# Fp4 feed-forward: the last chunk's middle values divided, rounded and scaled back in two halves

**Trace summary.** How to read it: one execution, slowest core, us unless ns; L and a number is a source line. 1 busy time by engine, 2 the same in 40 slices (tenths; PEclk the granted TensorE clock), 3 DMA queues, 4 the chain that set the end, 5 groups by cost and what they waited for, 6 DMA issues and landing times. The chain is left out here.

```text
span 3757.8 us, 61674 instructions
## 1 busy us (share of the span) xinstructions
PE 3150.6 (84%) x20415; PEld 1975.6 (53%) x20415; DVE 2525.3 (67%) x7057; ACT 1992.2 (53%) x2981; POOL 1128.5 (30%) x1154
## 2 busy tenths in 40 slices
PE   4759999786659967999999599687678885999899
PEld 2533333344548842222222488566666674887687
DVE  8888997676974468999995744543585345666565
ACT  1238988663214446999999144322332234663464
POOL 3355550112425631001010266246432651001000
PEclk8879999997959988999999599799888997999899
DMA  1034430000021131000000411411201113000100
GB/s 55 1 124 130 129 127 13 1 1 23 1 116 41 43 111 54 24 22 26 20 20 2 168 43 43 139 29 44 73 23 61 44 39 113 1 1 1 65 9 12
DMA packets 87167, 187.18 MB, mean 50 GB/s; under 512 B 23168, under 2 KB 41408, under 8 KB 83792
## 3 DMA queue, kind: packets, MB, share of 16 engines
q1 hardware_dynamic: 60048, 117.66, 9.3%
q0 software_dynamic: 26816, 65.58, 5.7%
HBM read 121.23 MB, written 61.34 MB: 49 GB/s over the span
## 5 line engine op out<-in xcount | busy, mean ns | idle before, releaser
L2473 ACT ACTIVATE core_pr<-core_two 128x1024 f32<-128x1024 f32 (+3 forms) x896 | 787.6, 935 | 49.9 <-PE core_two L2440 46.1
L2509 DVE TENSOR_REDUCE core_mx<-core_one 128x1 f32<-128x512 f32 x778 | 491.7, 684 | 21.6 <-PE core_one L2392 14.3
L2452 PE MATMUL core_ps_o<-core_pr,core_vals 128*32 128x512 f32 (+3 forms) x3584 | 434.6, 560 | 1.8 <-ACT core_oT L2484 1.5
L2392 PE MATMUL core_one<-arena,queries 64*128 64x512 bf16 (+3 forms) x1472 | 375.8, 363 | 28.2 <-PEq L62 18.4
L2440 PE MATMUL core_two<-queries,arena 64*128 64x512 bf16 (+3 forms) x1792 | 342.4, 360 | 9.4 <-ACT core_pr L2473 6.8
L2392 PEld LDWEIGHTS core_one<-arena,queries 64*128 64x128 bf16 x1472 | 113.1, 94 | 296.4 <-DVE core_mx L2509 131.8
L2326 POOL COPY core_vals<-arena 128x288 f32<-128x288 f32 x32 | 14.7, 459 | 689.0 <-PE core_ps_o L2452 689.0
L2503 DVE CUSTOM_DVE_ANT_0 core_junk<-core_one,core_over 128x512 bf16<-128x512 f32 (+4 forms) x334 | 202.2, 644 | 25.7 <-PE core_one L2392 21.0
L2440 PEld LDWEIGHTS core_two<-queries,arena 64*128 64x128 bf16 x1792 | 94.5, 94 | 201.9 <-ACT core_pr L2473 145.6
L2479 ACT ACTIVATE core_over<-core_two 128x1024 f32<-128x1024 f32 (+4 forms) x167 | 159.8, 958 | 56.7 <-PE core_two L2415 47.1
L413 POOL DMA_INDIRECT expert_out<-arena,moe_first_dest_index x142 | 139.5, 982 | 148.4 <-ACT arena L588 129.3
(11 more groups left out here) (612 smaller groups left out, 8117.4 us busy)
## 6 DMA issues: line engine op xcount, KB each, us to landing
arena<-expert_out SPq DMA_DIRECT2D x64, 256.0 KB, 3.5
expert_rows<-arena SPq DMA_DIRECT2D x13, 512.0 KB, 12.6
core_w_raw<-in_m_up POOLq DMA_DIRECT2D x25, 256.0 KB, 3.4
m_hi<-core_w_hi POOLq DMA_DIRECT2D x25, 256.0 KB, 2.4
m_lo<-core_w_lo POOLq DMA_DIRECT2D x25, 256.0 KB, 3.0
q_parts<-qkv_parts SPq DMA_DIRECT2D x16, 384.0 KB, 2.6
k_parts<-qkv_parts SPq DMA_DIRECT2D x16, 384.0 KB, 3.3
queries<-q_parts SPq DMA_DIRECT2D x64, 96.0 KB
```

The source lines that it names most:

```text
L2392: pe.matmul(one[bank[e]][:, 0:width], q_sb[rows, hq, pair, qt * P:(qt + 1) * P], k_sb[rows, hq, pair, kc * CW:kc * CW + width], start=True ...
L2452: mm = pe.matmul(ps_o[h * 32:(h + 1) * 32, off:CW], vals[:, hq % 2, j, h, :], pr[:, (n * N2 + k) % KEPT, h // 2, h % 2, off:CW], start=(j ...
L2473: a.activation(pr[:, step % KEPT, i, :, off:CW], two[spot[e] % 2][:, :, off:CW], ACT.Exp, scale=HD ** -0.5).then_inc(s_wide, 1)
L2509: v.tensor_reduce(at, scores, AX.X, ALU.max).then_inc(s_read, 1)
```

**Old kernel.**

- median of 3 runs: 3755.76 us (3753.72 to 3757.83)
- profiled execution, its own time: 3759.6 us
- span of its trace: 3757.8 us
- last chunk, first stage: L1446, L1447, L1448, L1449: 0.89, 0.89, 1.63, 1.62 us, from 169.34 to 174.47 us
- last chunk, first stage: L1461: 174.62 to 177.20 us
- last chunk, first stage: the four tiles' turning begins: 177.26, 178.62, 180.60, 182.52 us
- first stage: chunk 6's last product and its addition: PE until 172.55 us, L1655 at 174.51 for 0.69 us
- second stage: L1438, L1461 of the last chunk: from 1039.56 and 1047.53 us, 2.59 us each
- second stage: chunk 6's addition: 1047.42 us
- GpSimd multiply of 128x512, of 128x1408: 1.05 and 2.59 us

**Reference program.**

```python
def fp4_quant_dequant(x):
    shape = x.shape
    xb = x.reshape(shape[:-1] + (shape[-1] // BLOCK, BLOCK))
    scale = jnp.max(jnp.abs(xb), axis=-1, keepdims=True) / 6.0
    scale = jnp.maximum(scale, jnp.float32(1e-12))
    xn = xb / scale
    idx = jnp.searchsorted(_MID, jnp.abs(xn))
    q = _GRID[idx] * jnp.sign(xn) * scale
    return q.reshape(shape)

def fp4_linear(x, w):
    xq = fp4_quant_dequant(x)
    wq = fp4_quant_dequant(w)
    return jnp.einsum('bsk,nk->bsn', xq, wq)
...
# middle values: silu(fp4_linear(x, w_gate)) * fp4_linear(x, w_up), then fp4_linear(..., w_down)
```

**Change tried.** In chunks 0 to 6 nothing changes. In chunk 7, GpSimd divides two tiles and then the other two, each signalled by itself; VectorE rounds each half in the same four operations; GpSimd scales each half back; TensorE waits for the first half before tiles 0 and 1, for the second before tiles 2 and 3. VectorE's addition of chunk 6 stays behind both roundings.

```diff
+    def share(self, ap, i):
+        n = self.nb // 2 * (ap.shape[1] // self.nb)
+        return ap[:, i * n:(i + 1) * n]
+
+    def divide_half(self, p, src, r, i):
+        self.mv.wait(p, r, "inverse")
+        p.wait_ge(self.s_out, r + 1)
+        p.tensor_tensor(self.share(self.cut(self.v, P), i), self.share(src, i),
+                        self.share(self.inverse[:], i).unsqueeze(2).to_broadcast([P, self.nb // 2, BLOCK]), ALU.mult).then_inc(self.s_divided, 1)
+
+    def round_half(self, v, i):
+        a, b = self.share(self.v[:], i), self.share(self.magic[:], i)
+        v.wait_ge(self.s_divided, i + 1)
+        link = Chain(v, self.s_rounded)
+        link.start(4 * i)
+        link.then(v.tensor_scalar(b.bitcast(U32), a.bitcast(U32), EXPONENT, None, ALU.bitwise_and))
+        link.then(v.tensor_scalar(b, b, 1.0, FP4_MAGIC, ALU.max, ALU.mult))
+        link.then(v.scalar_tensor_tensor(a, a, BELOW, b, ALU.mult, ALU.add))
+        link.then(v.tensor_tensor(a, a, b, ALU.subtract))
+
+    def back_half(self, p, dst, i):
+        t = dst.shape[1]
+        p.wait_ge(self.s_rounded, 4 * (i + 1))
+        q = self.share(self.cut(self.v, P), i).rearrange("p (t b) k -> p t b k", t=t)
...
+        p.tensor_tensor(dst, q, scale, ALU.mult).then_inc(self.s_back, 1)
...
-                fh.round(v, c)
+                if c < last:
+                    fh.round(v, c)
+                else:
+                    fh.round_half(v, 0)
+                    fh.round_half(v, 1)
...
-                fh.divide(p, blocks(h[:, c % 2]), c)
-                h_back(c)
+                if c < last:
+                    fh.divide(p, blocks(h[:, c % 2]), c)
+                    h_back(c)
+                else:
+                    fh.divide_half(p, blocks(h[:, c % 2]), c, 0)
+                    fh.divide_half(p, blocks(h[:, c % 2]), c, 1)
+                    p.wait_ge(s_ht, c * CT + 2)
+                    for i in range(2):
+                        part = hq[:, i * CT // 2:(i + 1) * CT // 2, 0:FFN0]
+                        fh.back_half(p, part.rearrange("p t (b k) -> p t b k", k=BLOCK), i)
...
-                fh.wait_done(pe, c)
+                if c < last:
+                    fh.wait_done(pe, c)
                 for t in range(CT):
+                    if c == last:
+                        pe.wait_ge(fh.s_back, 2 * t // CT + 1)
```

More of the change, by code:

```diff
@@ L1406, in __init__ @@
         self.s_vec, self.s_pool, self.s_out = (st.sem(f"{name}_{n}") for n in ("vec", "pool", "out"))
+        self.s_divided, self.s_rounded, self.s_back = (st.sem(f"{name}_{n}") for n in ("divided", "rounded", "back"))
     def on(self, v):
@@ L1464, in wait_done @@
         eng.wait_ge(self.s_out, r + 2)
+    def share(self, ap, i):
[19 more added lines that the diff above has]
+        q = self.share(self.cut(self.v, P), i).rearrange("p (t b) k -> p t b k", t=t)
+        scale = self.share(self.scale[:], i).rearrange("p (t b) -> p t b", t=t).unsqueeze(3).to_broadcast([P, t, self.nb // 2 // t, BLOCK])
+        p.tensor_tensor(dst, q, scale, ALU.mult).then_inc(self.s_back, 1)
 FFN0_CUTS = [(0, P), (P, P), (2 * P, FFN0 - 2 * P)]
```

**Estimate beforehand.** The last chunk's chain was taken to bound each stage's end: GpSimd divides, VectorE rounds, GpSimd scales back, TensorE turns. Savings of 3.1 + 1.1 + about 0.3 = 4.5 us from 3755.76 gave 3751.3 us, range 3748.0 to 3754.5.

**Outcome.** New time over old: 0.9977, so close to no change.

The changed kernel took 3749.62 us, the median of 11 runs (3742.29 to 3758.24), against 3755.76 us of the kernel before in its 11 runs beside it (3753.72 to 3764.18). The ratio is 0.9977, with a 95% interval of 0.9967 to 0.9987: between 4.9 and 12.4 us less. The profiled execution took 3754.24 us, with a span of 3752.4 us against 3757.8.

What follows compares the result with a forecast made beforehand.

Steps and rivals of the forecast that it cites:

- The hold between VectorE and GpSimd: Last chunk: a VectorE tensor_scalar waits for a running GpSimd multiply, so the first half's mask ends near 169.7 us.
- The first stage: Last chunk of the first feed-forward stage: TensorE's third tile can't start before 177.45 us instead of 180.6, leaving 3.1 us.
- clock term: TensorE's clock staying up over its shorter pause: perhaps 1 us more in the first stage, about 0.3 us in the sum.
- The second stage: Last chunk of the second feed-forward stage: VectorE's head ends near 1056.0 us, before its last addition, so only 1.1 us is gained.

**Why the prediction was right and where it missed.**

The main cause of the measured gain is that TensorE turns the first two tiles of the last chunk while VectorE and GpSimd still work on the other two. When TensorE alone was made to wait for both halves, with everything else of the change kept, the kernel took 1.0008 of the time before, against 0.9986 as the mean of three comparisons of the changed kernel, and the last chunk, from its division to its last addition (its tail), took 19.4 and 19.3 us in the two feed-forward stages instead of 14.4 to 16.5 and 16.6. How large the gain of the first stage came out in a trace went with TensorE's clock.

**The hold between VectorE and GpSimd: right, a little too small.** The prediction said that a VectorE tensor_scalar waits for a running GpSimd multiply, so that the first half's mask would end 3.1 us after the division began; it ended after 3.11 us, taking 1.62 us instead of 0.53. With the division whole again the mask took 0.53 us and each stage was only 0.1 us longer, so halving the division brings almost nothing. What the prediction left out is the other direction: the first scaling, started while such a VectorE operation ran, took 1.66 instead of 1.39 us. With this and other small delays, the second half was scaled 11.0 us after the division began, where 10.8 were forecast.

**The first stage: forecast 3.1 us, plus 0.3 for the clock; measured 4.19 us in the first pair of traces, 2.35 us by means.** In the first pair the third tile's turning began 11.18 us after the division instead of 13.96, 2.8 us sooner, and from there to the last addition it took 3.21 us at full clock instead of 4.62, another 1.4 us. That 1.4 is the clock term, and it is no constant: in two further traces of the same kernel the clock was at 0.62 and 0.63 from the first turned tile on, the third tile was turned after 11.84 and 11.85 us, the rest took 4.54 and 4.65, and the tail was 16.4 and 16.5 us long. The kernel before had 18.58 us in one trace (clock 0.57) and 17.64 in another (0.67). The means are 18.11 and 15.76 us; the traces with the nearest clocks, 0.67 before and 0.62 or 0.63 after, leave 1.1 to 1.3 us. The prediction also left out a wait: TensorE's first product waits for VectorE's addition of the chunk before, which stands behind both roundings and began 9.6 us after the division instead of 7.9. TensorE stood idle for 1.33 us there at full clock. At the lower clock that late product, and no longer the scaling, held the third tile, 0.8 us after its half was scaled.

**The second stage: right to 0.1 us.** Forecast was 1.1 us, since VectorE would still be busy with the statistics and the normalisation that the next stage begins with (its head); measured 17.59 to 16.60 us, and 16.6 in all three traces. The addition of the chunk before came 1.7 us later after the division where 1.3 were forecast, and the head's end still fell within 0.3 us of the forecast. TensorE was done 2.2 us before VectorE came to the addition. With the halves in the first stage alone this tail was 17.65 us again.

**The total: the step that failed is the sum "3.1 + 1.1 + about 0.3 = 4.5 us", in its clock term and in what it put at nothing.** The comparison gave a ratio of 0.9977, which is 8.6 us less (4.9 to 12.4). That is beyond the sum, and past the 0.2% within which the prediction had put 0.85 of its chances; on 3755.76 us it gives 3747.1, under the forecast range of 3748.0 to 3754.5, though the median itself, 3749.62 us, lies inside. The clock term was put at 0.3 us and measured 1.4 in that comparison's pair of traces, which brings the two tails to 5.2 us; by the means of all traces of the two kernels it is nothing (4.10 us before and 4.13 after, from the third tile to the last addition). Everything outside the two tails was put at nothing, and it doesn't stand still: the instructions behind the second stage, alike in all kernels, took from 2692.7 to 2704.6 us in eight traces. Repeated unedited, the changed kernel gave 0.9995 and 0.9986, and the kernel before against itself 0.9996. Over all these runs of the changed kernel, 33, and the 67 runs before beside them the difference is 5.0 us, known to about 2 us with scatters of 5.0 and 3.8 us (standard deviations). That this is near the forecast 4.5 is in part luck: the tails, from which the forecast was made, add up to 3.4 us by means and to 5.2 us in the first pair, and that the 5.0 us are all from them isn't shown.

What the first comparison had beyond its tails, some 3 us, is within the noise (its interval reaches down to 4.9 us) and goes with the granted clock of the whole run: 0.9168 on average in its eleven runs of the changed kernel, 0.9151 and 0.9150 in the two repeats, where 0.001 of it goes with some 2 us. What made the clock higher in those runs stays open.

**What to carry to other kernels.**

Cutting the last block of a pipeline pays at the hand-over to an engine that stands idle, here TensorE; halving the first step between two engines that hold each other's operations (a GpSimd multiply, with a VectorE tensor_scalar behind it) brought 0.1 us a stage here. Before counting a shorter chain as gain, look at what stands in the receiving engine's own list: here TensorE was done 2.2 us before VectorE, busy with the next stage's head, came to the addition, and only 1.0 us of the second stage's gain was left. Look also at what the cut pushes back: an addition for which TensorE's first product waits went 1.7 us later. And where an effect is a few us in a program whose clock wanders, time the kernel before against itself too, repeat the comparison, and read the size from the stretch that changed: three comparisons of one kernel lay from 0.05% to 0.23% under 1.

**What was not expected of the hardware.**

- The hold works both ways: a GpSimd multiply begun 0.11 us after a VectorE tensor_scalar of 0.53 us took 1.66 us instead of 1.39, and a VectorE tensor_scalar of 128x704 caught by a GpSimd multiply ended 0.38 us after it.
- The same kernel with the same pause of TensorE (1.14 and 1.11 us) kept the clock at 2.4 GHz over the following 7 us in one trace and fell to a mean of 0.62 of it in another, 2.0 us of difference in a stretch of 7.
- Eight traces of instructions that are alike, about 2700 us of them, differ by up to 11.9 us.
